# Causal attention with shorter diagonal score matmuls, and their strips of key rows in descending order

### What is the reference?

```python
xn = _layernorm(x)
Q, K = _rope(split_heads(xn @ wq.T)), _rope(split_heads(xn @ wk.T))
V = split_heads(xn @ wv.T)
scores = jnp.einsum('bhqd,bhkd->bhqk', Q, K) * (1.0 / math.sqrt(8))
scores = jnp.where(jnp.triu(jnp.ones((N, N), dtype=bool), k=1), -jnp.inf, scores)
attn = jax.nn.softmax(scores, axis=-1)
out = jnp.einsum('bhqk,bhkd->bhqd', attn, V)
ffn = (xn @ CB.T) * (SCB * (1.0 / 127.0)) + bias
return x + out.transpose(0, 2, 1, 3).reshape(B, N, D) @ wo.T + ffn
```

### What was edited?

Diagonal groups stream only what each strip needs.

`score_tile` becomes two functions. For rows of queries, strip 32r of a diagonal block drops the last 96 - 32r columns of keys. For rows of keys, strip 32r drops the first 32r columns of queries, and the four strips of a diagonal group are issued from the last to the first. Groups that don't lie on the diagonal stay as they were; the number of matmuls is the same.

```diff
-            def score_tile(psum, at, size, keys, queries):
+            def key_rows(psum, at, size, queries, keys, diagonal):
 
                 for strip in range(0, P, STRIP):
-                    mm = pe.matmul(psum[strip:strip + STRIP, at:at + size], keys[:, strip:strip + STRIP], queries,
+                    n = size - (P - STRIP - strip if diagonal else 0)
+                    mm = pe.matmul(psum[strip:strip + STRIP, at:at + n], queries[:, strip:strip + STRIP], keys[:, 0:n],
                                    start=True, stop=True)
+                return mm
+
+            def query_rows(psum, at, size, keys, queries, diagonal):
+
+                for strip in reversed(range(0, P, STRIP)) if diagonal else range(0, P, STRIP):
+                    n = strip if diagonal else 0
+                    mm = pe.matmul(psum[strip:strip + STRIP, at + n:at + size], keys[:, strip:strip + STRIP],
+                                   queries[:, n:size], start=True, stop=True)
                 return mm
...
-                        mm = score_tile(psA, (u % 2) * SEQ + at + k, size, stack(qs, i, j, t * P, P), stack(ks, i, j, k, size))
+                        mm = key_rows(psA, (u % 2) * SEQ + at + k, size, stack(qs, i, j, t * P, P), stack(ks, i, j, k, size),
+                                      k + size == w)
...
-                    mm = score_tile(out_bank, col, size, stack(ks, i, j, b * P, P), stack(qs, i, j, hf * HALF + q0, size))
+                    mm = query_rows(out_bank, col, size, stack(ks, i, j, b * P, P), stack(qs, i, j, hf * HALF + q0, size),
+                                    kind != FULL)
```

### What did one profiled run look like?

How to read it: one execution, slowest core, us unless ns; L and a number is a source line. 1 busy time by engine, 2 the same in 40 slices (tenths; PEclk the granted TensorE clock), 3 DMA queues, 4 the chain that set the end, 5 groups by cost and what they waited for, 6 DMA issues and landing times.

```text
span 246.2 us, 10075 instructions
## 1 busy us (share of the span) xinstructions
PE 232.0 (94%) x4278; PEld 120.7 (49%) x4278; DVE 216.0 (88%) x590; ACT 186.6 (76%) x368; POOL 105.1 (43%) x169
## 2 busy tenths in 40 slices
PE   6788798999999999999999999999999999999993
PEld 6355363244345456544555456545554555555352
DVE  6998589999999999999998999899999988996064
ACT  2177711379988996889879888998888889889951
POOL 5488839619357385492422043105400540152030
PEclk9999999999999999999999999999999999999999
DMA  6735577000212723440044004500740130010422
GB/s 187 250 123 181 184 214 208 13 4 7 68 67 75 208 69 111 152 136 4 4 157 129 4 3 139 150 3 13 241 122 4 45 91 3 5 44 4 136 85 85
DMA packets 15877, 22.94 MB, mean 93 GB/s; under 512 B 1988, under 2 KB 10564, under 8 KB 15832
## 3 DMA queue, kind: packets, MB, share of 16 engines
q1 hardware_dynamic: 15764, 22.29, 29.4%
q10 hardware_dynamic: 68, 0.02, 0.0%
HBM read 13.70 MB, written 8.39 MB: 90 GB/s over the span
## 4 chain that ended last, share of the span: by engine, by line
PE 76%; DVE 12%; ACT 4%; issue 3%; DMA 3%; POOL 2%; SPq 0%; POOLq 0%; DVEq 0%
PE psA L969 24%; PE psB L969 23%; PE psV L1041 22%; DVE prod L851 6%; DMA rest<-o_scratch 2%; PE psA L924 2%; POOL rstd L491 1%; DVE rest L864 1%; PE psB L957 1%; ACT ring L732 1%; DVE prod L813 1%; DMA o_scratch<-ot 1%; PE psA L1083 1%; PE psB L952 1%; DVE rot L820 1%
## 5 line engine op out<-in xcount | busy, mean ns | idle before, releaser
L851 DVE CUSTOM_DVE_ANT_0 prod<-psA,cmask 128x128 f32<-128x128 f32 (+7 forms) x256 | 178.0, 754 | 13.4 <-PE psA L969 12.2
L732 ACT ACTIVATE ring<-psB 128x512 f32<-128x512 f32 x288 | 153.7, 605 | 22.1 <-PE psB L969 19.0
L969 PE MATMUL psB<-qs,ks 128*32 128x512 bf16 (+3 forms) x1536 | 99.1, 327 | 0.1
L969 PE MATMUL psA<-ks,qs 128*32 128x512 bf16 (+3 forms) x1536 | 92.8, 327 | 2.8 <-DVE mx L851 2.5
L1041 PE MATMUL psV<-ring,va 128*32 128x512 f32 (+3 forms) x768 | 76.7, 487 | 0.3 <-POOL ring L576 0.3
L969 PEld LDWEIGHTS psB<-qs,ks 128*32 128x32 bf16 x1536 | 41.4, 96 | 47.2 <-ACT ring L732 21.6
L576 POOL TENSOR_SCALAR_AFFINE_SELECT ring<-ring 128x512 f32<-128x512 f32 x64 | 39.4, 634 | 43.0 <-ACT ring L732 42.8
L969 PEld LDWEIGHTS psA<-ks,qs 128*32 128x32 bf16 x1536 | 34.1, 96 | 37.5 <-DVE mx L851 20.2
L556 POOL CAST shifts<-mx 128x16 bf16<-128x16 f32 x16 | 3.1, 197 | 65.8 <-DVE mx L851 65.8
L1041 PEld LDWEIGHTS psV<-ring,va 128*32 128x32 f32 x768 | 22.3, 109 | 16.0 <-issue 7.6
L851 DVE DVE_READ_ACCUMULATOR2_ANT mx<- 128x1 f32 x256 | 21.2, 83 | 0.0
(11 more groups left out here) (98 smaller groups left out, 153.6 us busy)
## 6 DMA issues: line engine op xcount, KB each, us to landing
qs<-q_scratch SPq DMA_DIRECT2D x16, 288.0 KB
ks<-k_scratch SPq DMA_DIRECT2D x16, 288.0 KB
o_scratch<-ot SPq DMA_DIRECT2D x12, 256.0 KB, 2.3
q_scratch<-ot SPq DMA_DIRECT2D x20, 128.0 KB, 2.3
k_scratch<-ot SPq DMA_DIRECT2D x12, 128.0 KB, 2.1
x_sb<-x SPq DMA_DIRECT2D x4, 256.0 KB, 4.2
rope_sb<-rope SPq DMA_DIRECT2D x2, 512.0 KB, 6.4
rot<-o_scratch SPq DMA_DIRECT2D x3, 256.0 KB, 4.5
```

The lines of the kernel that those rows point to most:

```text
L732: act.activation(ring[:, s % P_RING, k * HALF:(k + 1) * HALF], bank_b(e % B_RING), ACT.Exp)\
L851: last = dve.tensor_tensor_reduce(masked_scores[:, u % 2, at:at + w], psA[:, (u % 2) * SEQ + at:(u % 2) * SEQ + at + w], cmask[:, SEQ - w: ...
L969: mm = pe.matmul(psum[strip:strip + STRIP, at:at + size], keys[:, strip:strip + STRIP], queries, start=True, stop=True)
```

### How fast was the old version?

| what | value |
|---|---|
| time, median of 3 | 248.04 us |
| span of the profiled execution | 246.2 us |
| TensorE matmul (PE) busy | 232.0 us, 94% |
| VectorE (DVE) busy | 216.0 us, 88% |
| ScalarE (ACT) busy | 186.6 us, 76% |
| GpSimd (POOL) busy | 105.1 us, 43% |
| chain that ended last | PE 76%, DVE 12%, ACT 4% |
| granted TensorE clock | 1.000 (2.4 GHz) |

### Did it help?

The kernel now needs 0.56% less time.

The changed kernel takes 246.84 us (median of 20 runs, 245.93 to 249.29) against 248.26 us for the kernel before (20 runs). The ratio is 0.9944, with a 95% interval of 0.9921 to 0.9968: faster by about 0.6%. The spans of the two profiled executions, at 1.000 both, differ by 2.0 us (246.2 and 244.2 us).

A forecast was written before the change was run, and what follows sets the result against it. TensorE was taken to set the pace, VectorE close behind. Removed columns save about nothing and the turned order costs 4 to 9 us, about half or more swallowed by waits: 248.0 + 2 = 250 us, range 243.5 to 253.

The forecast's parts named there:

- the strips of one group stream side by side: Score matmuls on TensorE: a group costs one strip's length, not the sum; four 512-column matmuls take 0.22 us.
- The longest strip is untouched, so the removed columns should save about nothing: Diagonal groups on TensorE: strips lose 96, 64, 32 and 0 columns, one keeps full length, so about no saving.
- a supply that all strips share: Rival on TensorE's strips: a shared supply would make the removed columns count; faster by any way had chance 0.25.
- the price of the descending order: Diagonal key-row groups: turning the strip order costs 4 to 9 us over 130 runs, about half or more swallowed by waits.
- six start steps: Key-row groups: a turn of the order there and back costs six gaps between strip starts, 30 to 66 ns.
- a matmul waits for those listed ahead of it on other strips: At turns of order: a group beginning with the last strip must wait for the strip that started last.
- The longer of its two steps, 11 ns: Gap between strip starts: about 5 ns by the loads, 11 ns by four matmuls (0.39 us against median 0.358).
- following groups slip into the freed strips: Rival in 512 diagonal groups: 10 us less TensorE work, about 6 let through by VectorE, 242 us; faster had chance 0.25.

### Why was the prediction wrong?

The prediction was 250 us and slower; the kernel took 246.84 us against 248.26 us and was faster, ratio 0.9944 (0.9921 to 0.9968).

- **Right: the strips of one group stream side by side.** Four matmuls of 512 columns occupied the array for 0.22 us, about one strip's length (512 columns at the granted 2.4 GHz are 0.213 us).
- **The step that failed: "The longest strip is untouched, so the removed columns should save about nothing".** That holds for one group and was carried over to the sequence. The untouched strip is the last one in the query-row groups (psA) and the first one in the key-row groups (psB), and the strips do not meet again between groups: each starts its next matmul when it is itself free. In the trace after, a key-row group listed as 160, 192, 224 and 256 columns started the other way about, 256 first and 160 last, behind a query-row group that freed the first strip earliest; on three of the strips the start came 2 to 3 ns after the strip's own matmul before had streamed. The Trainium skill, "TensorEngine Tiling (Array Packing)", section Key Properties, says "Tiles operate independently"; this trace agrees, with a group that took at least 23 ns from its second start to its last, in the reverse of its list. The Trainium skill's page "TensorE: Matmul & The Clock Gate", Part 3, The mechanism, has matmuls start strictly in program order; by it the change, with its descending order, would have saved nothing here, and these starts decide against it for strips of unequal length.
- **The main cause, shown:** the gain comes from shortening both kinds of group, so that every strip's lane gets shorter. With the query-row groups shortened alone the kernel took 247.71 us (ratio 0.9968, interval up to 1.0011), with the key-row groups alone 248.22 us (0.9985, up to 1.0025), with both, in ascending order, 246.60 us (0.9929, 0.9892 to 0.9966). The main stage, from the first to the last start of a query-row matmul, fell by 0.5, 0.1 and 1.9 us. With the query-row groups alone shortened the last strip still streamed 165.1 us of that stage, as before, and with both every strip streamed 155 to 156 us. Halves that do not add up speak against a supply that all strips share, in which only the sum of columns counts.
- **Wrong: the price of the descending order.** The prediction let each turn of the order cost six start steps, 30 to 66 ns, 4 to 9 us in all. The order alone, with nothing shortened, took 248.04 us (ratio 0.9993, 0.9955 to 1.0030), and the ascending order with everything shortened took as long as the change. The assumption behind it, that a matmul waits for those listed ahead of it on other strips, is the one that the starts above refute. The longer of its two steps, 11 ns, was also misread: it sets the 0.39 us of four matmuls of 512 columns against 0.358 us, the median of all lengths, while those four took 0.379 us each, which leaves 3 to 4 ns.
- **The way to faster was named, and mis-sized.** The prediction gave "following groups slip into the freed strips" as a rival, with 10 us less work for TensorE, 6 us of them let through by VectorE, and 242 us. The mean score matmul did fall by 13 to 14 ns, which is 10.4 us per lane (27 ns times 1,536, by four), but the median fell by 1.4 us. VectorE's idle time ahead of the maxima, 13.4 us before, fell only to 12.0, its share of the chain that ended last rose from 12% to 20%, and the profiled span fell by 2.0 us.
- **Where the other 8 us went.** By the start times in the traces, each strip streamed about 9.6 us less in the main stage and stood idle 7.2 us more: 4.4 us of these follow a wait for VectorE to release a buffer of scores, 1.8 us a wait for an exponential of ScalarE. With the maxima taken over half of their columns, which cut VectorE's time in them from 178.0 to 108.6 us, the change was worth 3.97 us (244.42 to 240.45), so VectorE held back about 2 us. The idle time then still grew by 5.6 us, 4.2 of them behind ScalarE. That a faster ScalarE would let these through is not shown, as no run changed it.

### What carries over to other kernels?

When a matmul is split over strips of the array, count the columns of each strip along the whole list and not the longest strip of each group: trimming pays where the trimmed strips alternate, so that no strip keeps its full total. Before pricing such a saving, look at the engines that read the result; here about three quarters of what the strips were spared in the main stage came back as waiting, and when VectorE was relieved, most of the waiting moved to ScalarE. Busy time of overlapping matmuls is no measure of the work: it rose by 6 us for the key-row groups, whose matmuls got shorter.

### What was not expected of the hardware?

Strips of a group started in another order than the list, tens of nanoseconds apart, where in the kernel before four equal matmuls and the loads for them had gone within about 0.02 us. A list order turned for 256 key-row groups cost nothing that 12 runs could tell (0.9993, 0.9955 to 1.0030). And halving the maxima, on an engine that was busy for 88% of the span, took only 1.5% off the kernel before: with four strips streaming side by side TensorE was close behind, at 83% of the chain that ended last in that run.
